# Joining four layers into two programs, with a new order of steps in the holographic layer

### What does this kernel compute?

```python
h = tokenizer(x)                       # 4x4 pooled queries attend to their own 16 pixels, 8 heads
h = ln(h + attention(h))               # L0: keys and values projected per block of 128 tokens, softmax, norm
h = ln(h + routed_ffn(h))              # L0: the 127 tokens of an image that its router ranks highest get a GELU MLP
h = ln(h + holographic(h))             # L1, below
h = ln(h + experts(h))                 # L1, below

# holographic: tanh phases of keys and queries, a causal sum over tokens
key_phase   = tanh(tanh(x @ Wk1 + bk1) @ Wk2 + bk2) * PI       # the same for the queries
content     = (cumsum(cos(kp) * v) * cos(qp) + cumsum(sin(kp) * v) * sin(qp)).sum(phases) / norm
positional  = (cumsum(vp * cosp) * cosp + cumsum(vp * sinp) * sinp) / sqrt(position)
gates       = softmax(relu(x @ Wg1 + bg1) @ Wg2 + bg2)
combined    = gates[0] * positional + gates[1] * content
out         = x + (ln(combined) * g + b) @ Wo + bo

# experts: 16 experts, the best 2 of each token
topk_vals, topk_idx = top_k(x @ gate_w + gate_b, 2); topk_w = softmax(topk_vals)
y = x + sum_k topk_w[k] * (relu(x @ w1[e_k] + b1[e_k]) @ w2[e_k] + b2[e_k])
out = (y - mean) / sqrt(var + eps) * gamma + beta
```

### What does the change do?

Attention and the routed layer become one program, and so do the holographic layer and the experts; the barriers inside each pair go. A stage function now returns one function per engine, and `rounds_of_two` interleaves the last steps of attention's second half with the first steps of the routed layer's first half. The slot buffers of both share one arena. The expert weights are loaded and centred at the start of attention (`expert_weights`), the up bias comes in by a broadcast DMA instead of by a diagonal product, and the result stays in `prepared_weights`. The holographic layer goes from 17 steps with a lag of 14 to 26 steps with a lag of 9; the small Silu activation that selects the table set stands once for a half and turn instead of four times, and the gate's `0.5 * t + 0.5` is folded into two other VectorE operations. During the last nine steps of the second half, `ending` makes the first two gates of the expert stage.

```diff
+def first_turn(steps, lag, stage, begun, early=None):
+    for k in range(steps):
+        for s in range(SLOTS):
+            behind = lag if s >= SLOTS // 2 else 0
+            if k >= behind and (s >= SLOTS // 2 or k >= begun):
+                stage(k - behind, 0, s)
+        if early is not None and k < lag:
+            early(k)
+
+def last_step(k, steps, lag, stage):
+    for s in range(SLOTS // 2, SLOTS):
+        stage(steps - lag + k, NU // SLOTS - 1, s)
+
+def rounds(eng, steps, lag, stage, ending=None):
+    first_turn(steps, lag, stage, 0)
+    later_turns(eng, steps, lag, stage)
+    for k in range(lag):
+        last_step(k, steps, lag, stage)
+        if ending is not None:
+            ending(k)
+
+def rounds_of_two(eng, first, second, early=None):
+    steps_a, lag_a, stage_a = first
+    steps_b, lag_b, stage_b = second
+    first_turn(steps_a, lag_a, stage_a, 0, early)
+    later_turns(eng, steps_a, lag_a, stage_a)
+    begun = 0
+    for k in range(max(lag_a, lag_b)):
+        if k < lag_a:
+            last_step(k, steps_a, lag_a, stage_a)
+        while begun * max(lag_a, lag_b) < (k + 1) * lag_b:
+            for s in range(SLOTS // 2):
+                stage_b(begun, 0, s)
+            begun += 1
+    first_turn(steps_b, lag_b, stage_b, begun)
+    later_turns(eng, steps_b, lag_b, stage_b)
+    for k in range(lag_b):
+        last_step(k, steps_b, lag_b, stage_b)
...
 holographic:
-    STEPS, BEHIND = 17, 14
+    STEPS, BEHIND = 26, 9
     TensorE steps (products)    1, 3, 4, 7, 8, 10, 11, 13, 14, 15 -> 1, 3, 4, 7, 10, 15, 16, 20, 21, 23
     ScalarE steps               0, 1, 3, 4, 6, 9, 10, 11, 12, 14, 15 -> 0, 2, 3, 4, 5, 14, 15, 18, 19, 22, 24
     VectorE steps               2, 5, 6, 7, 8, 9, 12, 13, 16 -> 2, 5, 6, 8, 9, 12, 19, 20, 25
-                V.tensor_scalar(gg[s], gt[s], 0.5, 0.5, ALU.mult, ALU.add).then_inc(S["gg"], 1)
-                V.tensor_tensor(gg[s], df[s], gg[s], ALU.mult).then_inc(S["dg"], 1)
+                V.scalar_tensor_tensor(gg[s], gt[s], 1.0, df[s], ALU.add, ALU.mult).then_inc(S["dg"], 1)
-                V.tensor_tensor(cb[s], gg[s], cts[s], ALU.add).then_inc(S["cb"], 1)
+                V.scalar_tensor_tensor(cb[s], gg[s], 0.5, cts[s], ALU.mult, ALU.add).then_inc(S["cb"], 1)
...
 expert_weights, in attention's first turn:
+            if 6 <= k < 6 + NB:          # TensorE
+                pe.wait_ge(S["w1"], 32)
+                nc.tensor.matmul(psum[:, 4 + c, :], K("centre"), raw[:, CH * c:CH * c + CH], start=True, stop=True).then_inc(S["vm"], 1)
+            if 7 <= k < 7 + NB:          # VectorE
+                V.scalar_tensor_tensor(up[:, CH * c:CH * c + CH], b1[:, CH * c:CH * c + CH], 1.0 / C, psum[:, 4 + c, :], ALU.mult, ALU.add)
...
 experts, TensorE:
-        logits(0, 0)
-        pe.wait_ge(S["dg"], 1)
-        for k in range(NE * FF // CH):
-            mm(ps[:, k, :], K("centre"), stage[:, CH * k:CH * k + CH], start=True, stop=False)
-            mm(ps[:, k, :], K("ones")[:, 0:P], diag[:, CH * k:CH * k + CH], start=False, stop=True).then_inc(S["vm"], 1)
-        turn_gates(0, 0)
-        logits(1, 1)
-        turn_gates(1, 1)
+        def ending(k):
+            if k == 0:
+                logits(0, 0, HID)
+            if k == 1:
+                logits(1, 1, HID + 1)
+            if k == 7:
+                turn_gates(0, 0, HID)
+            if k == 8:
+                turn_gates(1, 1, HID + 1)
```

More of the change, by code:

```diff
@@ L788, in turn @@
                     stage(k - behind, i, s)
-                elif not (isinstance(i, int) and i == 0):
+                else:
                     stage(k - behind + steps, i - 1, s)
-    turn(0)
     turn(1)
@@ L795, in rounds, with __init__, buffers, sb @@
         turn(i)
-    for k in range(steps - lag, steps):
-        for s in range(SLOTS // 2, SLOTS):
-            stage(k, NU // SLOTS - 1, s)
+def last_step(k, steps, lag, stage):
[25 more added lines that the diff above has]
+        last_step(k, steps_b, lag_b, stage_b)
+class Arena:
+    def __init__(self, nc, ctx, name, cols):
+        self.t, self.cols = ctx.enter_context(nc.sbuf_tensor(name, [P, SLOTS, cols], F32)), cols
+    def buffers(self):
+        used = [0]
+        def sb(name, cols):
+            at = used[0]
+            used[0] += (cols + 7) // 8 * 8
+            assert used[0] <= self.cols, name
+            return [self.t[:, s, at:at + cols] for s in range(SLOTS)]
+        return sb
 def area(ps, s, b):
@@ L1170, in stage @@
                 n = SLOTS * i + s
+                if isinstance(i, int) and i == 0:
+                    act.wait_ge(free, NU - SLOTS + s + 1)
                 act.wait_ge(S["n1_c"], past(n - (SLOTS - 1)))
@@ L1237, in stage, with attention_and_ffn, _, holographic @@
                 n1.scale(dve, SLOTS * i + s, s, h(i, s))
-        rounds(dve, STEPS, BEHIND, stage)
+        return STEPS, BEHIND, stage
+    return tensor, scalar, vector
+def attention_and_ffn(nc, ctx, K, W, H, psum, prepared, drams):
+    arena = Arena(nc, ctx, "slots", 5440)
+    at_pe, at_act, at_dve, done = attention(nc, ctx, K, W, H, psum, arena.buffers())
+    ff_pe, ff_act, ff_dve = routed_ffn(nc, ctx, K, W, H, psum, arena.buffers(), done)
+    ew_sp, ew_pe, ew_pool, ew_dve = expert_weights(nc, ctx, K, W, psum, prepared, drams)
+    block = ctx.enter_context(nc.Block())
+    @block.sync
+    def _(sp):
+        ew_sp(sp)
+    @block.gpsimd
+    def _(pool):
+        ew_pool(pool)
+    @block.tensor
+    def _(pe):
+        rounds_of_two(pe, at_pe(pe), ff_pe(pe), ew_pe(pe))
+    @block.scalar
+    def _(act):
+        rounds_of_two(act, at_act(act), ff_act(act))
+    @block.vector
+    def _(dve):
+        rounds_of_two(dve, at_dve(dve), ff_dve(dve), ew_dve(dve))
 PI = 3.1415925
-def holographic(nc, ctx, K, W, H, psum, fetch):
-    STEPS, BEHIND = 17, 14
+def holographic(nc, ctx, K, W, H, psum, sb):
+    STEPS, BEHIND = 26, 9
     S = Sems(nc, ctx, "ho", Norm.names("n1", "n2") +
[L1250 to L1255, removed]
+             " pr0 pr1 pr2 pr3 pr4 pr5 pr6 pr7 pr8 sn0 sn1 wg gb silu0 hs a1 a2 vps g1 g1s vt vts tk uk kf tq uq qf sa sb sas sbs"
+             " ct cts gd gt mr mi mrs mis rr ri pos df dg cb nb wo hb o")
     sq, r, hs = sb("sq", UT), sb("r", UT), sb("hs", UT)
@@ L1587, in experts, with one, two @@
     RX = 4
-    S = Sems(nc, ctx, "mo", "mw mwn w2c dg vm vs_ b2s b2n b2c b2m b2z"
-             " hs hl hb lgp lg m1 e1 p1 q1 b1 l2 m2 e2 p2 q2 b2 dd ex s1 w1 w2 g1 g2 g gtp gts"
+    S = Sems(nc, ctx, "mo", "hs hl hb lgp lg m1 e1 p1 q1 b1 l2 m2 e2 p2 q2 b2 dd ex s1 w1 w2 g1 g2 g gtp gts"
              " xg hid rel y ev fat fht sqa va ra na ga ha sz mz xz sqz vz rz o st0 st1 held gput gin0 gin1 gin2 gin3")
[L1592 to L1610, removed]
+    halves = [arena.t[:, 2 * k:2 * k + 2, :].rearrange("p s c -> p (s c)") for k in range(2)]
+    HALF_FREE, ALL_FREE = 30, 32
+    used = [0, 0]
+    def one(cols, half=0):
+        at = used[half]
+        used[half] += (cols + 7) // 8 * 8
+        assert used[half] <= 2 * arena.cols
+        return halves[half][:, at:at + cols]
+    def two(cols, half=0):
+        return [one(cols, half) for s in range(2)]
+    hs, hl = two(UT), one(UT)
+    lg, e1, p1, b1, l2, e2, p2, b2, g1, g2, gate, gts = (two(NT * NE) for n in range(12))
+    m1, q1, m2, q2, dd, ex, s1, v1, v2 = (two(NT) for n in range(9))
+    sm, mn, vs, rs = (two(NT) for n in range(4))
+    gx, xg = one(NE * UT), one(RX * UT)
+    hid, hb, fs = one(RX * 2 * UT, 1), two(UT, 1), one(UT, 1)
+    xc, sq, ya, yb = (two(UT, 1) for n in range(4))
     gates_dram = nc.dram_tensor("mo_gates", (2, 2, NE * UT), F32, kind="Internal").ap()
@@ L1699, in _, with tensor, logits, turn_gates @@
         sp.wait_ge(S["st1"], 16 * 2 * U * (NU // 2))
-    @block.tensor
-    def _(pe):
+    def tensor(pe):
         mm = nc.tensor.matmul
-        def logits(g, s):
+        def logits(g, s, bank=GL):
             pe.wait_ge(S["hl"], g + 1)
-            pe.wait_ge(S["gts"], past(g))
+            if bank == GL:
+                pe.wait_ge(S["gts"], past(g))
             for t in range(QT):
-                m = mm(ps[:, GL, GR * t:GR * t + GR], hl[:, P * t:P * t + P], W("mo_gate"), start=True, stop=True)
+                m = mm(ps[:, bank, GR * t:GR * t + GR], hl[:, P * t:P * t + P], W("mo_gate"), start=True, stop=True)
             m.then_inc(S["lgp"], 1)
-        def turn_gates(g, s):
+        def turn_gates(g, s, bank=GL):
             pe.wait_ge(S["g"], g + 1)
-            nc.tensor.transpose(ps[:, GL, P:2 * P], gate[s], K("ident")).then_inc(S["gtp"], 1)
+            nc.tensor.transpose(ps[:, bank, P:2 * P], gate[s], K("ident")).then_inc(S["gtp"], 1)
         def output_biases(n, s):
@@ L1788, in body, with run, scalar @@
                     turn_gates(n + 2, s)
[L1790 to L1795, removed]
+        def run():
+            pe.wait_ge(S["gts"], 2)
+            for e in range(2):
+                up(0, 0, e)
+            pe.wait_ge(free, ALL_FREE)
```

(153 more changed lines are left out.)

242 lines of the change are left out of this document (118 added, 124 removed).

### What did one profiled run look like?

The page is one execution under the profiler, slowest core; times in us unless marked ns, Lnnn a source line. Parts: engine busy times, 40 slices in busy tenths (PEclk is TensorE's granted clock), DMA queues, the critical chain, the costliest instruction groups (busy, mean ns, idle before and its releaser), DMA issues. The chain is left out here.

```text
span 2294.1 us, 39637 instructions
## 1 busy us (share of the span) xinstructions
PE 1938.0 (84%) x12394; PEld 982.7 (43%) x12394; DVE 1538.8 (67%) x3679; ACT 1378.8 (60%) x2607; POOL 634.0 (28%) x757
## 2 busy tenths in 40 slices
PE   6998988988987888887777678887768999999997
PEld 2333333333434655565444445555543333333332
DVE  2887877877995555555999766556655555655654
ACT  4664654645653777776777656666544666666664
POOL 5997877878871000000000011111100000000000
PEclk9999998999997999998999978998879999999999
DMA  5887767777761000000000100000007656556561
GB/s 201 226 235 204 225 199 203 205 203 219 204 182 52 1 1 0 0 0 0 1 0 0 28 1 1 0 0 0 0 1 168 135 124 142 130 131 140 124 139 32
DMA packets 89804, 221.11 MB, mean 96 GB/s; under 512 B 27985, under 2 KB 32081, under 8 KB 77137
## 3 DMA queue, kind: packets, MB, share of 16 engines
q1 hardware_dynamic: 89680, 219.40, 36.7%
HBM read 205.73 MB, written 13.63 MB: 96 GB/s over the span
## 5 line engine op out<-in xcount | busy, mean ns | idle before, releaser
L1828 ACT ACTIVATE mo_hid<-psum 128x1024 f32<-128x1024 f32 x256 | 255.7, 1022 | 203.3 <-PE psum L1729 203.2
L253 PE MATMUL psum<-tok_x,tok_wkc 64*64 64x256 f32 x2048 | 284.5, 397 | 61.6 <-DVE tok_zp L700 46.9
L1956 DVE SCALAR_TENSOR_TENSOR mo_xg<-mo_hs,mo_gx 128x512 f32<-128x512 f32 x256 | 176.4, 690 | 223.3 <-PE psum L1729 220.4
L253 PE MATMUL psum<-tok_x,tok_wvc 64*64 64x256 f32 x2048 | 283.9, 398 | 4.9 <-DVE tok_zp L700 4.9
L1445 POOL TENSOR_TENSOR ho_mr<-ho_vps,ho_tab 128x256 f32<-128x256 f32 x32 | 23.3, 728 | 926.6 <-ACT ho_vps L1394 926.5
L1729 PE MATMUL psum<-mo_xg,mo_stage 64*128 64x512 f32 x1024 | 256.1, 619 | 0.4 <-ACT mo_hid L1828 0.3
L1736 PE MATMUL psum<-mo_hid,mo_w2c 128*64 128x512 f32 x1024 | 247.7, 605 | 0.0
L253 PEld LDWEIGHTS psum<-tok_x,tok_wkc 64*64 64x64 f32 x2048 | 129.5, 135 | 272.6 <-issue 232.3
L685 DVE TENSOR_TENSOR tok_kq<-psum,tok_qs 128x512 f32<-128x512 f32 x256 | 174.5, 682 | 87.5 <-PE psum L253 87.4
L377 POOL TENSOR_TENSOR tok_zh<-tok_zp 128x256 f32<-128x256 f32 x256 | 197.1, 770 | 22.7 <-DVE tok_zp L700 22.6
L700 DVE TENSOR_TENSOR tok_zp<-psum,tok_wide 128x512 f32<-128x512 f32 x256 | 174.1, 680 | 20.7 <-DMA tok_wide<-tok_shared 15.1
(11 more groups left out here) (289 smaller groups left out, 4203.5 us busy)
## 6 DMA issues: line engine op xcount, KB each, us to landing
tok_wide<-tok_shared SPq DMA_DIRECT2D x256, 256.0 KB, 6.7
mo_gx<-mo_gates SPq DMA_DIRECT2D x128, 512.0 KB, 6.4
tok_x<-x SPq DMA_DIRECT2D x32, 1024.0 KB, 7.8
tok_x<-x SPq DMA_DIRECT2D x64, 512.0 KB, 5.6
tok_shared<-tok_share SPq DMA_DIRECT2D x32, 256.0 KB, 3.8
out<-mo_yb SPq DMA_DIRECT2D x64, 64.0 KB, 5.1
weights_sb<-weights_in SPq DMA_DIRECT2D x1, 1725.0 KB, 8.5
consts_sb<-consts SPq DMA_DIRECT2D x1, 1036.0 KB, 4.8
```

Source lines behind the costliest of these rows:

```text
L253: return nc.tensor.matmul(out, lhsT, rhs, start=start, stop=stop, **kw)
L1828: A(images(hid[:, at:at + 2 * UT]), ps[:, b:b + 2, :], ACT.Relu).then_inc(S["rel"], 1)
L1956: V.scalar_tensor_tensor(xg[:, at:at + UT], hs[s], 1.0, gx[:, e * UT:(e + 1) * UT], ALU.add, ALU.mult).then_inc(S["xg"], 1)
```

### How long did it take before?

| | |
|---|---|
| median of 3 runs | 2289.12 us |
| profiled execution, its own time | 2295.93 us |
| its span in the profile | 2294.1 us |
| TensorE (PE) busy | 1938.0 us, 84% |
| VectorE (DVE) busy | 1538.8 us, 67% |
| ScalarE (ACT) busy | 1378.8 us, 60% |
| GpSimd (POOL) busy | 634.0 us, 28% |
| granted TensorE clock, mean | 0.934 |

### Did it help?

Faster: a run takes 0.56% less time than it did.

The changed kernel takes 2277.94 us, the median of 16 runs (2266.17 to 2284.9), against 2288.69 us for the kernel before, also 16 runs. The ratio is 0.9944, with a 95% interval of 0.993 to 0.9957: a gain clear of the noise, of about half of a per cent, where 2.1% was forecast. A time within 1% of the kernel before had been given a chance of 0.08.

What follows compares the result with a forecast made beforehand. In the holographic turn no engine was taken as full; the order of waits sets it. 2289 - 12 + 3 - 37 gave about 2243 us, and a small allowance for removed operations made it 2240 us, range 2203 to 2268.

Steps and rivals of the forecast that it cites:

- The joint of the holographic layer and the experts: From the first half's last tokens to steady expert work: of 69 us some 22 stay; gain about 37 us.
- The merge returns most of VectorE's idle time: Between attention and routed layer: merging returns most of VectorE's 16.5 us of idle, less extra table loads, about 12 us.
- Preparing the expert weights in attention: At attention's start: preparing the expert weights there takes back about 3 us.
- the first half's later end in its turn: Holographic layer, before the experts: the first half now ends later in its turn, a charge of 5 us.
- a longer first turn: Holographic layer's first turn: it now carries the second half sooner, a charge of 5 us.
- the gate chain and the gates' trip through memory: Between holographic layer and experts: about 9 us to one tile's gates, more for the second, then memory; some 22 us stay.
- The steady turn of the holographic layer: Inside the holographic layer: the turn, 46.7 us before, stays at 46 to 47 us, no gain and no loss.
- the feared lengthening by 8 us a turn: Holographic turns: the new order's waits add 8 us, eight times, ending at 2307 us; chance of slower 0.04.
- the 3 us that were allowed for removed VectorE and ScalarE operations: Small allowance for removed VectorE and ScalarE operations, taking the sum from about 2243 to 2240 us.

### Why was the prediction wrong?

The direction was right and the size was not: 49 us were forecast and 11 came. **The main cause is that only one of the two joints gained.** The joint of the holographic layer and the experts gave 24.9 us in the traces, where 37 were forecast; the joint of attention and the routed layer, from which 12 us were expected, cost 10.2 us. Of the 38 us between forecast and result the first of these accounts for 12 and the second for 22.

- **"The merge returns most of VectorE's idle time" is the step that failed.** VectorE idled 16.5 of the 37 us around the joint of attention and the routed layer, and 12 of them were to come back when attention's last steps ran between the routed layer's first. That counted idle microseconds and not the order in the queue. VectorE took its instructions in the order of its queue: the routed layer's ranking of two units, some 10 us in one piece, was queued ahead of attention's last residual, whose input was ready as the ranking began (1083.0 us) and which ran at 1092.7 us. TensorE waited 11.09 us for it, the second half of attention ended late, and the second half of the routed layer, which needs it, started late; VectorE's idle time was moved behind the ranking, not filled. The stretch from attention's last activation (the scaling of its normed tokens) to the routed layer's last token copy shows it, cut at the second half's first product in the routed layer, in us:

| kernel | to that product | from there | whole stretch |
|---|---|---|---|
| before | 44.2 | 188.2 | 232.4 |
| changed | 52.5 | 190.1 | 242.6 |
| attention's last steps first in VectorE's queue alone | 47.4 | 191.7 | 239.1 |
| attention's last steps first on all three engines | 43.4 | 193.3 | 236.7 |
| the same, and TensorE's wait of 3.77 us filled with products | 43.5 | 188.4 | 231.9 |
| changed, and TensorE's wait of 11.09 us filled with products | 49.7 | 190.3 | 240.0 |

The interleaving made the second half start 8.3 us later. VectorE's order alone gave 5.1 us of that back, and attention's last steps first on all three engines gave all of it back. Two more kernels with this joint as in the changed kernel show 52.5 and 51.7 us in the first column, and 242.6 and 240.1 us for the whole. The kernel with attention's last steps first on all engines took 2271.25 us (0.9923 of the kernel before, 0.99 to 0.9946). That ratio and the changed kernel's (0.9944, 0.993 to 0.9957) overlap, so the traces, one of each kernel, carry this reading, and the timed runs only agree with it.
- **The clock was left out of the sum.** After the 11.09 us wait the granted clock was 0.50, that is 1.2 GHz of 2.4, and a group of four products took 2.07 us instead of 1.13. With constant products put into that wait the clock was 1.00 in it and 0.86 in the 12 us behind it, the groups took 1.13 us, and the second half started 2.8 us sooner; but the whole stretch, 240.0 us, is hardly shorter than the 240.1 us of the kernel with only the old holographic order put back, whose joint is untouched, so in the changed kernel the clock's share is not above the spread. With attention's last steps first there was a shorter wait, 3.77 us, and then 15 us at half clock, and the part behind the second half's start was 5.1 us longer than in the kernel before. Filling that wait brought it from 193.3 to 188.4 us, and the whole from 236.7 to 231.9 us, against 232.4 in the kernel before. So by the traces undoing the interleaving returned some 9 us ahead of the second half's start, and the clock took part of it back behind; the timed runs of these two kernels, 0.9923 and 0.9916 of the kernel before, do not tell the second part apart. The kernel before ran at half clock at this joint too (0.50 from 1088 to 1093 us), but VectorE was ranking then, 4.79 of the 5 us, and the second half's first products came at 1.13 us again. The Trainium skill, "TensorE: Matmul & The Clock Gate", section "Part 1: The HAM clock gate", says that the lower clock is the default and that activity lifts it; these traces agree, 0.50 behind the idle wait and 1.00 with the wait filled.
- **VectorE's queue alone does not explain the whole loss.** With attention's last steps first in VectorE's queue alone, and the other two engines still interleaved, the kernel took 2279.2 us (0.9958, 0.9937 to 0.9979), no better than the change; 20 us at the joint ran at a clock of 0.50. Some 4 us of the late start stayed. How these divide between the queues of TensorE and ScalarE, with the table loads that the mixing adds, was not tried.
- **Preparing the expert weights in attention, 3 us, cannot be told from nothing.** From attention's first to its last activation, with this preparation, it took 334.6 to 339.9 us in the seven traces that have it, 336.8 us in the mean, and 335.1 us in the one without.
- **The joint of the holographic layer and the experts was right in its mechanism, and two terms of its sum were off.** The forecast took 69 us from the first half's last tokens to expert work, let 22 of them stay, and charged 5 us for the first half's later end in its turn and 5 us for a longer first turn: 37 us. The 69 us ran to steady expert work at 1745 us, but the 22 us, the gate chain and the gates' trip through memory, only to the first product; to the first product, at 1737.5 us, it was 61.7 us before, and the changed kernel needs 22.5 us. The first half ends 4.4 us later in its turn. From the first GpSimd operation of the first holographic turn to that of the last it is 330.2 us instead of 320.2, so 10.0 us and not 5: the first turn, which the second half now joins at step 9 of 26 and no longer at step 14 of 17, grew from 37.3 to 45.1 us, and the six after it together by 2.2 us. 61.7 - 22.5 - 4.4 - 10.0 is 24.8 us, the measured gain.
- **What made up that gain.** With the old 17 steps and lag of 14 alone put back, the seven turns were 10.5 us shorter and the end behind them 16.3 us longer, and the kernel took 2284.56 us (0.9976). With the first gates made behind the second half's last nine steps instead of between them, the way to the first expert product was 4.0 us longer (2283.44 us, 0.9975). The weights that are ready and the missing barrier were not tried alone. The traces show that the way from the start of the logits to the first expert product fell from 28.9 to 22.1 us: before, the second pair's logits (1726.20 us) stood behind the products that centre the weights (1716.51 to 1725.49 us), 16.9 us behind the first pair's; now they follow these after 1.9 us.
- **The steady turn of the holographic layer stayed as forecast.** It was to neither gain nor lose; it was put at 46 to 47 us from a count of GpSimd operations in 280 us, and the last full turn took 47.5 us before (1591.04 to 1638.57) and 47.7 us after (1613.13 to 1660.80), though ScalarE loads its tables four times a turn and not twice and its busy time in 280 us, six turns, rose from 173.33 to 181.84 us. So the feared lengthening by 8 us a turn did not come, and nor did the 3 us that were allowed for removed VectorE and ScalarE operations.

The 3.2 us by which attention's first activation came sooner (718.3 and 715.1 us) are not explained: the change leaves the tokenizer ahead of it alone, and that activation lay between 714.9 and 723.7 us in the seven traces that have the merged programs.

### What carries over to other kernels?

Before the tail of one stage is interleaved with the head of the next, look for the longest uninterrupted piece of work that the head puts into any engine's queue, and ask what of the tail stands behind it there; idle microseconds in a window say only what could be filled, not what will be. A joint can also hold long waits of TensorE (11.09 and 3.77 us here), so price the products after such a wait at the lower clock too, and ask whether another engine waits for them. When two traces are compared at a joint, take the same kind of event in both, the first product or the full rate, and not one of each.

### What did the runs show of the hardware?

Twice a wait of TensorE was followed by slow products: 11.09 us of idle by groups at 2.07 us instead of 1.13, and 3.77 us of idle by 15 us at half clock. Products whose result nobody reads, put into these waits (9.76 and 3.62 us of them), kept the granted clock at 1.00 within the longer wait (0.86 in the 12 us behind it) and at 1.00 in the windows behind the shorter one.

A stretch of the same code did not repeat to better than 5 us between traces: attention, from its first to its last activation, took 334.6 to 339.9 us in the seven of the merged programs. Its first turns differ; its later turns took 43 to 45 us in each. From the holographic layer's first token copy to the first expert product, where five of these kernels have the same steps, it was 399.8 to 401.2 us.
